# Setup of a quantise, route and experts kernel: order of the first loads, and place of an adapter factor

**Trace summary.** The page is one execution under the profiler, slowest core; times in us unless marked ns, Lnnn a source line. Parts: engine busy times, 40 slices in busy tenths (PEclk is TensorE's granted clock), DMA queues, the critical chain, the costliest instruction groups (busy, mean ns, idle before and its releaser), DMA issues.

```text
span 1078.7 us, 13170 instructions
## 1 busy us (share of the span) xinstructions
PE 900.7 (84%) x4141; PEld 698.5 (65%) x4142; DVE 587.7 (54%) x572; ACT 471.8 (44%) x427; POOL 202.1 (19%) x200
## 2 busy tenths in 40 slices
PE   1298949949823269999999999999993899999997
PEld 1255525525523258788888888888882788778885
DVE  2779899999998799867000001500003455555553
ACT  6768899999994503222322222222223311222220
POOL 0000001010000023443232233323212212222200
PEclk9788969969955569999999999999997899999999
DMA  5443262222152528858222222622218344444420
GB/s 185 118 125 104 80 233 100 80 99 98 60 197 68 224 79 303 316 201 308 97 78 97 84 91 79 220 97 78 93 57 259 128 163 163 163 163 153 134 86 40
DMA packets 50487, 148.42 MB, mean 138 GB/s; under 512 B 15584, under 2 KB 15584, under 8 KB 50272
## 3 DMA queue, kind: packets, MB, share of 16 engines
q1 hardware_dynamic: 32320, 83.25, 22.8%
q0 software_dynamic: 12384, 45.98, 12.5%
q10 hardware_dynamic: 5760, 18.89, 4.4%
HBM read 106.32 MB, written 45.45 MB: 141 GB/s over the span
## 4 chain that ended last, share of the span: by engine, by line
PE 62%; DVE 26%; issue 5%; ACT 4%; DMA 2%; DVEq 1%; POOL 0%; ACTq 0%; POOLq 0%
PE main L1147 53%; DVE qrow L866 10%; DVE buckets L852 4%; PE psg L1147 3%; PE pst L1266 3%; DVE mask L847 2%; DVE wslots L979 2%; DVE wslots L1004 1%; PE pst L1307 1%; DVE qrow L862 1%; PE psl L1147 1%; ACT buckets L662 1%; DMA par<-n_L_cond_scaling_factors 1%; DVE gring L852 1%; DVE yout L852 1%
## 5 line engine op out<-in xcount | busy, mean ns | idle before, releaser
L1147 PE MATMUL main<-wslots,split 128*128 (+1 forms) x2496 | 587.0, 393 | 0.9 <-DVE wslots L979 0.9
L1147 PEld LDWEIGHTS main<-wslots,split 128*128 128x128 f32 x2496 | 464.9, 188 | 99.6 <-issue 4.6
L706 ACT COPY yout<-main 128x1024 f32<-128x1024 f32 x36 | 36.5, 1014 | 295.5 <-PE main L1147 295.5
L1004 DVE CAST wslots<-stage 128x1024 fp32r<-128x1024 f32 x48 | 46.1, 960 | 177.3 <-PE main L1147 174.9
L1147 PE MATMUL main<-raw,stage 128*128 128x512 f32 x288 | 132.0, 615 | 1.1 <-ACT raw L594 1.1
L532 POOL TENSOR_TENSOR split<-gring,split 128x1024 fp32r<-128x1024 f32 x34 | 83.2, 2448 | 251.3 <-ACT gring L700 251.3
L1147 PEld LDWEIGHTS main<-raw,stage 128*128 128x128 f32 x288 | 56.1, 199 | 67.2 <-issue 65.7
L866 DVE COPY_PREDICATED qrow<-mask,buckets 128x2048 f32<-128x2048 uint8 x40 | 99.0, 2474 | 0.7
L1015 DVE TENSOR_TENSOR wslots<-wslots 128x1088 fp32r<-128x1088 f32 x8 | 9.8, 1285 | 133.6 <-ACT wslots L772 133.6
L662 ACT ACTIVATE buckets<-xa,par 128x2048 int32<-128x2048 f32 x40 | 80.5, 2013 | 0.0
L666 ACT ACTIVATE buckets<-buckets,par 128x2048 f32<-128x2048 int32 x40 | 79.8, 2005 | 0.0
(11 more groups left out here) (193 smaller groups left out, 893.5 us busy)
## 6 DMA issues: line engine op xcount, KB each, us to landing
stage<-in_L_ffn_expert_w SPq DMA_DIRECT2D x48, 512.0 KB, 5.2
y_dram<-yout ACTq DMA_DIRECT2D x36, 512.0 KB, 2.6
xa<-in_x SPq DMA_DIRECT2D x8, 1024.0 KB, 6.3
q_dram<-qrow SPq DMA_DIRECT2D x8, 1024.0 KB, 4.1
raw<-in_L_ffn_expert_w SPq DMA_DIRECT2D x16, 512.0 KB, 6.4
stage<-in_x SPq DMA_DIRECT2D x16, 512.0 KB, 5.2
out<-yout SPq DMA_DIRECT2D x16, 512.0 KB, 2.7
m_dram<-mev POOLq DMA_DIRECT2D x8, 544.0 KB, 3.0
```

The source lines that it names most:

```text
L706: nc.scalar.copy(yout[:, b, :], main[:, b, :]).then_inc(y_out, 1)
L1004: V.tensor_copy(expart(wslots, odd, 0)[:, c, :], stage[:, c % RING, :]).then_inc(exp_hi, 1)
L1147: return nc.tensor.matmul(o, l, r, start=start, stop=stop)
```

**Starting point.**

| What | Value |
|---|---|
| Time, median of 3 runs | 1081.73 us (1081.0 to 1081.83) |
| The profiled execution's own time | 1080.53 us |
| Its span in the trace | 1078.7 us |
| Mean granted TensorE clock | 0.908 |
| TensorE matmul (PE) busy | 900.7 us, 84% |
| VectorE (DVE) busy | 587.7 us, 54% |
| ScalarE (ACT) busy | 471.8 us, 44% |
| Chain that ended last, by engine | PE 62%, DVE 26%, issue 5%, ACT 4%, DMA 2% |
| Quantisation: first quotient on ScalarE, end of the last selection on VectorE | 12.23 us, 345.4 us |

**Reference program.**

```python
# layer 0: quantise each element in the group that |x| falls into, then 8 experts, top 2
gi  = sum(abs(x)[..., None] <= thresholds, -1)          # 8 groups
d, zp = deltas[min(gi, 7)], zero_points[min(gi, 7)]
q   = where(gi == 8, 0, (clip(round(x / d) + zp, 0, 63) - zp) * d)
w_e = softmax of the two largest of (q @ gate_w), put back on the 8 experts
x   = x + einsum('bsh,eho,bse->bso', q, expert_w, w_e)
# layer 1: linear with a low-rank adapter for each batch row, then a linear layer with selected rows
c   = x @ weight.T + bias + scale[id] * ((x @ lora_a[id].T) @ lora_b[id].T)
dense = c @ w2.T + b2
hits  = softmax(c @ centroids.T / 0.1) > 0.01           # 64 clusters
x   = x + where(any(hits, 1)[:, None] & any(hits, 0)[assignments], dense, 0)
```

**Patch.** The synchronisation engine's queue now begins with the thresholds and the zero points, ScalarE's queue with the deltas and the scaling factors; before, all four went out on ScalarE's queue while the tokens were first on the other. The tokens of pair 1 are loaded right behind the first four blocks of W2. The adapter factor is no longer loaded, transposed and split at the start: its load, transposes (`turn_lora`) and high part stand in the last pair of the quantisation, its remainder behind it. The W2 blocks move up by one place in the halves of `main`, in ScalarE's groups and in the semaphore counts. The absolute values of a pair stand behind its first quotient instead of ahead of it. The transpose of the last token tile uses the other half of `main`.

```diff
@@ -340,16 +340,16 @@
             def load_w2(g):
                 sp.dma_start(w2raw[:, g % RING, :], w2[rows(g), :]).then_inc(w2_in[g % RING], 16)
 
+            for n, source in ((0, thresholds), (2, zero_points)):
+                sp.dma_start(par[:, n, :], source.partition_broadcast(P)).then_inc(par_in, 16)
             load_x(0)
             sp.dma_start(stage[0:CL, 0, :], centroids).then_inc(centroids_in, 16)
-            sp.dma_start(stage[:, 1, :], lora_a.rearrange("a r i -> (a r) i")).then_inc(lora_a_in, 16)
             for g in range(RING):
                 load_w2(g)
+            load_x(1)
             for g in range(RING, KC):
-                sp.wait_ge(setup_T, 2 + g - RING + 1)
+                sp.wait_ge(setup_T, 1 + g - RING + 1)
                 load_w2(g)
-                if g == RING + 1:
-                    load_x(1)
             for k in range(KC):
 
                 sp.dma_start(stage[:, 0, k * P:(k + 1) * P].rearrange("p (a r) -> p a r", a=A),
@@ -371,6 +371,8 @@
                     sp.dma_start(y_dram[FULL * P:, :], x[0:(MT - FULL) * P, :]).then_inc(filled, 16)
                 if p == NP - 1:
 
+                    sp.wait_ge(prod, KC + 1)
+                    sp.dma_start(stage[:, 1, :], lora_a.rearrange("a r i -> (a r) i")).then_inc(lora_a_in, 16)
                     sp.wait_ge(prod, KC + 2)
                     for c in range(KC):
                         if c >= 4:
@@ -388,6 +390,7 @@
                 sp.dma_start(stage[:, c, :], ew_v[n] if isinstance(n, int) else
                              ew_v[bass.ds(n, 1)].rearrange("o p n -> p (o n)")).then_inc(stage_in[c], 16)
 
+            sp.wait_ge(setup_T, KC + 2)
             for c in range(RING):
                 fetch(2 * KC + c, c)
             with sp.Fori(1 + 2 * KC // RING, E * KC // RING) as r:
@@ -483,7 +486,7 @@
 
             def load(j):
                 if j == 0:
-                    pool.wait_ge(setup_T, 2)
+                    pool.wait_ge(setup_T, RING)
                 else:
                     pool.wait_ge(prod, 1 if j == 1 else j + 1)
                 pool.dma_start(w1f[(j + 1) % 2], w1_v[j]).then_inc(w1_in[(j + 1) % 2], 16)
@@ -576,7 +579,7 @@
 
         @block.scalar
         def _(act):
-            for n, source in enumerate((thresholds, deltas, zero_points, scaling)):
+            for n, source in ((1, deltas), (3, scaling)):
                 act.dma_start(par[:, n, :], source.partition_broadcast(P)).then_inc(par_in, 16)
             wide = lambda a: a.rearrange("p b h -> p (b h)")
             spread = lambda a: a.rearrange("p (k c) -> p k c", k=KC)
@@ -586,12 +589,12 @@
                 nc.scalar.copy(w2c[:, :, :], spread(main[:, 0, 0:KC * CL])).then_inc(setup_out, 1)
 
             def adapter_factor():
-                act.wait_ge(setup_T, 2)
-                nc.scalar.copy(ath[:, 0, :, :], spread(main[:, 1, :])).then_inc(setup_out, 1)
+                act.wait_ge(setup_T, KC + 2)
+                nc.scalar.copy(ath[:, 0, :, :], spread(main[:, 0, :])).then_inc(setup_out, 1)
 
             def w2_rows(g):
-                act.wait_ge(setup_T, g + 3)
-                nc.scalar.copy(raw0[:, :, g * P:(g + 1) * P], spread(main[:, g % 2, :])).then_inc(setup_out, 1)
+                act.wait_ge(setup_T, g + 2)
+                nc.scalar.copy(raw0[:, :, g * P:(g + 1) * P], spread(main[:, (g + 1) % 2, :])).then_inc(setup_out, 1)
 
             def adapter_high():
                 act.wait_ge(prod, 1)
@@ -608,7 +611,7 @@
                 act.wait_ge(q_T, t + 1)
                 if t >= 2:
                     act.wait_ge(gate, t - 1)
-                nc.scalar.copy(qT[:, t % 2, :, :], spread(main[:, 0, :]) if t == NT - 1 else pst[:, :, :]
+                nc.scalar.copy(qT[:, t % 2, :, :], spread(main[:, 1, :]) if t == NT - 1 else pst[:, :, :]
                                ).then_inc(q_Tout, 1)
 
             def logits(t):
@@ -621,13 +624,10 @@
                 if p == 0:
                     if g == 1:
                         centroid_columns()
-                    elif g == 2:
-                        adapter_factor()
-                    elif g > 2:
-                        w2_rows(g - 3)
+                    elif g >= 2:
+                        w2_rows(g - 2)
                     if g == G:
-                        for n in range(G - 2, KC):
-                            w2_rows(n)
+                        w2_rows(KC - 1)
                     return
                 if g == 2:
                     take(2 * p - 2)
@@ -644,6 +644,8 @@
                         merged((3 * p - 7) // 2)
                     else:
                         merged(3 * p // 2 - 3)
+                elif g == 6 and p == NP - 1:
+                    adapter_factor()
                 elif g == G and p in (3, 5):
                     merged((3 * p - 5) // 2)
 
@@ -652,7 +654,6 @@
                 act.wait_ge(x_in[p % 2], 16 * (p // 2 + 1))
                 if p >= 2:
                     act.wait_ge(picked, G * (p - 1))
-                nc.scalar.activation(wide(magnitude[p % 2]), wide(xa[:, p % 2, :, :]), ACT.Abs)
                 for g in range(G + 1):
                     if g < G:
                         if p >= 1:
@@ -661,7 +662,9 @@
                             act.wait_ge(steps_known, 1)
                         nc.scalar.activation(wide(bucket[g]).bitcast(I32), wide(xa[:, p % 2, :, :]), ACT.Copy,
                                              scale=by(par2[:, 1, :], g)).then_inc(steps_ready, 1)
-                    if g >= 1:
+                    if g == 0:
+                        nc.scalar.activation(wide(magnitude[p % 2]), wide(xa[:, p % 2, :, :]), ACT.Abs)
+                    else:
                         act.wait_ge(steps_ready, G * p + g)
                         nc.scalar.activation(wide(bucket[g - 1]), wide(bucket[g - 1]).bitcast(I32), ACT.Copy,
                                              scale=by(par[:, 1, :], g - 1)).then_inc(scaled, 1)
@@ -770,6 +773,7 @@
             for k in range(KC):
                 act.wait_ge(m_in[k % 2], 16 * (k // 2 + 1))
                 nc.scalar.copy(w2part(wslots, 0)[:, k, :], w2part(wf, 1)[:, k, :]).then_inc(m_hi, 1)
+            act.wait_ge(ath_lo, 1)
             adapter_columns(0)
             high(0, 0)
             act.wait_ge(m_lo, KC)
@@ -803,8 +807,8 @@
             wide = lambda a: a.rearrange("p b h -> p (b h)")
 
             def adapter_rest():
-                dve.wait_ge(setup_out, 2)
-                V.tensor_tensor(ath[:, 1, :, :], main[:, 1, :].rearrange("p (k c) -> p k c", k=KC),
+                dve.wait_ge(setup_out, KC + 2)
+                V.tensor_tensor(ath[:, 1, :, :], main[:, 0, :].rearrange("p (k c) -> p k c", k=KC),
                                 athf[:, 0, :, :], ALU.subtract).then_inc(ath_lo, 1)
 
             def constants():
@@ -832,9 +836,7 @@
 
             def other(p, g):
 
-                if (p, g) == (0, 2):
-                    adapter_rest()
-                elif (p, g) == (0, 7):
+                if (p, g) == (0, 7):
                     constants()
                 elif (p, g) == (1, 3):
                     adapter_low()
@@ -876,6 +878,7 @@
 
             for p in range(NP):
                 quantise(p)
+            adapter_rest()
 
 
             dve.wait_ge(gate_out, NT)
@@ -1163,21 +1166,23 @@
                 last = nc.tensor.transpose(main[:, 0, k * CL:(k + 1) * CL], stage[0:CL, 0, k * P:(k + 1) * P],
                                            ident[0:CL, 0:CL])
             last.then_inc(setup_T, 1)
-            pe.wait_ge(lora_a_in, 16)
-            for k in range(KC):
-                last = nc.tensor.transpose(main[:, 1, k * P:(k + 1) * P], stage[:, 1, k * P:(k + 1) * P],
-                                           ident[:, :])
-            last.then_inc(setup_T, 1)
             for g in range(KC):
                 pe.wait_ge(w2_in[g % RING], 16 * (g // RING + 1))
-                pe.wait_ge(setup_out, g + 1)
-                if g == 1:
-                    pe.wait_ge(ath_lo, 1)
+                if g >= 1:
+                    pe.wait_ge(setup_out, g)
                 for k in range(KC):
-                    last = nc.tensor.transpose(main[:, g % 2, k * P:(k + 1) * P],
+                    last = nc.tensor.transpose(main[:, (g + 1) % 2, k * P:(k + 1) * P],
                                                w2raw[:, g % RING, k * P:(k + 1) * P], ident[:, :])
                 last.then_inc(setup_T, 1)
-            pe.wait_ge(setup_out, KC + 2)
+            pe.wait_ge(setup_out, KC + 1)
+
+            def turn_lora():
+                pe.wait_ge(lora_a_in, 16)
+                pe.wait_ge(prod_out, KC - 1)
+                for k in range(KC):
+                    last = nc.tensor.transpose(main[:, 0, k * P:(k + 1) * P], stage[:, 1, k * P:(k + 1) * P],
+                                               ident[:, :])
+                last.then_inc(setup_T, 1)
 
             def stationary(m, k):
                 if m == 1:
@@ -1216,7 +1221,7 @@
```

(3 more changed lines are left out.)

**After the run.** Run time went down by 0.78%.

The changed kernel takes 1073.69 us (median of 6 runs, 1069.19 to 1074.38), against 1081.02 us for the kernel before in the same comparison. The ratio is 0.9922, with a 95% interval of 0.9906 to 0.9938: faster by 0.6 to 0.9%. The profiled execution took 1074.24 us, with a span of 1072.4 us and a mean granted clock of 0.915.

The account below looks back on a forecast made before the run. The prediction took ScalarE to set the pace in the first 60 us, with no later slack. Gains of 11 us there, less about 0.8 in the last pair, gave net 10.2 us: 1071.5 us, range 1067.5 to 1076.0.

Parts of the forecast that it names:

- the 10.2 us forecast: Whole kernel: net gain of 10.2 us, from 11 gained before the first bias product less about 0.8 in the last pair.
- ScalarE sets the pace until the first bias product: First 60 us: ScalarE sets the pace, the whole quantisation hangs on it, and no later slack swallows a shift.
- the waits of 7.05 and 1.21 us of the W2 copies: Setup, ScalarE: the 7.05 us wait for W2's block 1 and the last copy's 1.21 us wait both go.
- the adapter's copy of about 1 us: Setup, ScalarE: the copy of the adapter leaves, a gain of about 1.0 us.
- parameters issued ahead of the tokens: Start of kernel: parameters first, on two queues, bring the first quotient from 12.23 to about 8.5 us, gaining 3.7.
- the absolute value behind the first quotient: Setup, ScalarE: the 1.9 us absolute value no longer fills idle time, leaving net 1.8 of the quotient's gain.
- the sum of 11 us: Setup: net 1.8 at the first quotient, about 1.0 for the adapter's copy, waits of 7.05 and 1.21 us.
- the last pair gives back 0.8 us: Last pair: ScalarE waits about 2.0 us for adapter transposes and copies 1.0; with 2.2 us slack VectorE loses about 0.8.
- The subtraction behind the last selection: Last pair, VectorE: the adapter's remainder subtraction falls into the wait for routing and costs nothing.
- the rest of the quantisation shifts as it is: From the first bias product to the end: no slack seen that would swallow a shift.
- the strongest case against the forecast: First bias product (15.76 us) wholly at 1.2 GHz, or lora_b late: 15 us lost, about 1087 us; slower given 0.03.
- the transfers of lora_b: Setup loads: the 64-byte transfers, moved up against W2, might land late; one alternative in the case for about 1087 us.

**Why the kernel became faster, and where the prediction missed.**

The main cause is one PSUM half that was held too long. In the kernel before, the adapter factor stood in the second half of `main` until VectorE had subtracted its high part, and VectorE did so only behind the third selection of the first pair, at 35.4 us, though the high part was ready at 23.2 us. TensorE waited 16.2 us to put the next W2 block there, and ScalarE, which sets the pace of the setup, 7.05 us for that block. With only that subtraction moved two selections forward, and all the adapter's work and all loads left where they were, the kernel took 1074.06 us against 1081.42 (ratio 0.9929, 0.9906 to 0.9952), within the intervals as much as the full change gains (0.9922, 0.9906 to 0.9938). With only the loads and the absolute values reordered it took 1082.96 us (ratio 1.0001, 0.9986 to 1.0016), and the 7.05 us wait was still there.

The Trainium skill, in Perfetto Trace Analysis, section "Tensor Engine Instruction (MATMUL, LD_WEIGHTS)", says that ScalarE, VectorE and GpSimd are strict FIFO, unlike TensorE's weight loads. By that rule the subtraction could not pass the selections ahead of it, and the trace agrees: it starts at 35.39 us, when the third selection (33.08 + 2.42 us) has all but ended.

The prediction was 1071.5 us, with a range of 1067.5 to 1076.0; the measured 1073.69 us lies inside. Of the 10.2 us forecast 7.3 came. Point by point:

- That ScalarE sets the pace until the first bias product, and that what is gained there reaches the end: right in the main. That product started 8.15 us earlier, and the span shrank by 6.3 us.
- That the waits of 7.05 and 1.21 us of the W2 copies go, and the adapter's copy of about 1 us with them: right. None of the three stands in the setup of the changed kernel, where all W2 copies follow ScalarE's own work.
- That parameters issued ahead of the tokens would bring the first quotient to about 8.5 us, a gain of 3.7: wrong. It came at 11.67 us, 0.56 earlier. The parameters did come sooner, all four by 7.65 us instead of 11.69, but the tokens, now third on their queue, took 10.0 us to land instead of 6.8. The estimate had set them back by the issue time alone, one microsecond. With the tokens put ahead of the two parameters again (the kernel took 1070.73 us) they took 6.1 us; then the zero points came at 9.67, and the first quotient at 11.55 us.
- That the absolute value behind the first quotient costs its 1.9 us: right, 1.80 us on the chain. As the first quotient gained only 0.56, the two together lost 1.2 us instead of gaining 1.8. So the sum of 11 us became 8.15: the gain of the first quotient is the mis-sized term, 3.1 us too large. That half of the change bought nothing.
- That the last pair gives back 0.8 us: right in kind, smaller in size. ScalarE waited 1.68 us for the transposes and copied for 1.01, and VectorE's clip of group 6 waited 0.43 us. The subtraction behind the last selection took 1.21 us and cost nothing, as forecast, since VectorE then waited 9.98 us for the last gate results.
- That the rest of the quantisation shifts as it is: not quite. The first bias product took 17.00 us instead of 15.76, and the third 16.54 instead of 15.43 on the chain. That the whole first product would run at the low clock, a part of the strongest case against the forecast, did not happen, but some of it came true. Nor did the transfers of lora_b hold it up: it started on ScalarE's last W2 copy. The longer first product goes with the reordered loads and absolute values, and not with the adapter's move. In the one profiled execution of each kernel it took 16.91 us with that half of the change alone, and 16.93 in the changed kernel with the tokens put first; it took 15.57 with the adapter's move alone, and 16.21 with the subtraction moved alone. So in the traces that half is a loss: with it the changed kernel ended its first product at 68.66 us, and without it at 66.13. The times do not tell the two apart (1073.69 and 1071.49 us, overlapping intervals), and how the new order makes the product longer stays open.

The sum from the traces: 7.05 + 1.21 + 0.9 for the waits and the adapter's copy (0.9 us is what such a copy adds to the chain of waits, as neighbours overlap), 0.56 for the first quotient, less 1.80 for the absolute value, is 7.9 of the 8.15 us; then 1.24 lost in the first product, another 0.56 by the last pair, 0.57 within it, and 0.5 regained by the end: 6.3 us in the profiled pair of executions, 7.3 by the medians.

**What to carry to other kernels.**

When an engine waits, follow the wait through to the buffer and ask who still holds it: here a 1.2 us subtraction on a third engine, queued behind selections that had nothing to do with it, cost 7 us on the path. Releasing the buffer earlier in that engine's program gave most of what moving the whole piece of work away gave: 7.3 of 9.3 us at the start of the first bias product. A small transfer that goes first on a queue is not free for the large one behind it, and an activation moved behind a wait may take its table load with it.

**What the runs showed of the hardware.**

Two 4 KB broadcast parameters ahead of the 1 MB of tokens on one queue held the tokens back by more than their issue time. The throughput of the core's DMA engines, 0 to 12 us in 40 slices of 0.3 us, first of the kernel before (tokens first), then of the changed kernel (two parameters first); each is one line of the DMA view:

```profile
GB/s 0 0 0 0 0 0 218 55 68 288 289 151 151 96 220 165 206 110 342 342 423 224 248 236 250 290 289 152 152 151 151 330 385 358 400 398 425 369 410 423
```

```profile
GB/s 0 0 0 0 0 1 3 4 3 2 3 4 3 6 1 4 3 4 58 197 303 300 343 396 396 423 437 410 437 246 219 218 259 232 259 232 219 205 191 273
```

With the tokens first data flows from 1.8 us on; with the parameters first only 1 to 6 GB/s flow until 5.4 us, and the tokens, issued at 1.64 us, land at 11.65.

ScalarE's table load came with its first activation instruction and took 1.28 us. In the kernel before it ran at 2.83 us while the engine waited for the tokens anyway; with the first quotient in front it stood behind the wait for the parameters, at 8.24 us in the changed kernel, and at 10.26 us, on the path, in the changed kernel with the tokens put first on their queue. The Trainium skill, in ScalarE: Activation LUTs, section "What ACT_TABLE_LOAD costs", gives 1283 ns for the load; the traces agree.

The granted clock and the rate of the matmuls disagreed in the changed kernel. Windows of TensorE during the first bias product: stretch, its length, busy time and matmuls, granted clock, DMA share, GB/s. First of the kernel before:

```profile
59.81:61.81 2.00, 2.00 (x3) 0.50 0.62 240
61.81:63.81 2.00, 2.00 (x4) 0.61 0.00 0
63.81:65.81 2.00, 2.00 (x6) 1.00 0.28 115
```

Then of the changed kernel:

```profile
51.66:53.66 2.00, 2.00 (x3) 1.00 0.03 8
53.66:55.66 2.00, 2.00 (x4) 1.00 0.00 0
55.66:57.66 2.00, 2.00 (x3) 1.00 0.00 0
57.66:59.66 2.00, 2.00 (x6) 1.00 0.00 0
```

Three to four matmuls in 2 us is the rate beside a granted clock of 0.50 and 0.61 in the kernel before, six that at 1.00. In the changed kernel the low rate lasts for 6 us under a record of 1.00. With the loads and the absolute values reordered alone, four such stretches of the same product held 3, 4, 3 and 6 matmuls, and there the record says 0.50, 0.50, 0.53 and 1.00. So the low rate of the changed kernel is taken here as that of the lower level, 1.2 GHz, in spite of its record. The setup says the same: eight transposes of a W2 block took 1.94 us in the kernel before under a record of 1.00 (at 18.63 us) as under 0.50 (at 44.57 us), and eight of the same shape behind the first product, at 1.00, took 1.04 us. The mean clocks of the two kernels, 0.908 and 0.915, can therefore not be held against each other. In the changed kernel the low rate lasts 2 us longer than before, and that goes with the 1.24 us that this product took longer. The Trainium skill, in TensorE: Matmul & The Clock Gate, section "Seeing it yourself", warns that the recorded clock events were seen to be unreliable on this chip; here the rate of the matmuls was the better witness.
